# Two one-hot dispatch tables of a mixture of experts, built choice by choice on VectorE

### What does this kernel compute?

```python
x = x + 0.5 * ffn(layernorm(x)); x = x + attn(layernorm(x)); x = x + 0.5 * ffn(layernorm(x))
# in ffn, behind its attention, t = normalised tokens (2048 x 256)
probs = softmax(t @ gate_w.T); topv, topi = top_k(probs, 6); topv = topv / sum(topv)
routed = sum over the 6 experts e of topv[e] * (silu(t @ eg_w[e].T) * (t @ eu_w[e].T)) @ ed_w[e].T
shared = (silu(t @ sg_w.T) * (t @ su_w.T)) @ sd_w.T
out = x + routed + shared
```

### What was edited?

hot_a and hot_b are both made by VectorE, in two instructions per choice: a comparison of a row of 16-bit numbers with one f32 scalar per partition, for hot_b followed by a multiplication with the token's number. The second table is 64 columns wide, of which 63 are multiplied. GpSimd's subtraction and ScalarE's two activations are gone. There are 6 buffers of the tables instead of 4, and in each step the shared expert's part stands ahead of the tables.

```diff
-ZG, AHEAD, YO, HOT, BACK = 8, 6, 4, 4, 8
+ZG, AHEAD, YO, HOT, BACK = 8, 6, 4, 6, 8
...
-        in_tile = over("in_tile", [P, TILES, TOPK], F16)
+        in_tile = over("in_tile", [P, TILES, TOPK])
...
-        hot_e = over("hot_e", [P, HOT, TOPK, HALF_SLOTS])
-        hot_b = over("hot_b", [P, HOT, TOPK, HALF_SLOTS], F16)
+        hot_b = over("hot_b", [P, HOT, TOPK, HALF_SLOTS + 1], F16)
...
-            pool.wait_ge(where_ready, 2)
-            for t in range(TILES):
-                if t >= HOT:
-                    pool.wait_ge(b_ready, t - HOT + 1)
-                pool.tensor_tensor(hot_e[:, t % HOT, :, :], iota_tile.unsqueeze(1).to_broadcast([P, TOPK, HALF_SLOTS]),
-                                   which_tile[:, t, :].unsqueeze(2).to_broadcast([P, TOPK, HALF_SLOTS]),
-                                   ALU.subtract).then_inc(e_ready, 1)
...
             def place_tokens(t):
-                pe.wait_ge(a_ready, t + 1)
-                pe.wait_ge(b_ready, t + 1)
+                pe.wait_ge(hot_ready, t + 1)
...
-                if t >= PLACE_AFTER:
-                    name_tokens(2 * (t - PLACE_AFTER))
...
             def hot(t):
                 if t >= HOT:
                     dve.wait_ge(hot_used, t - HOT + 1)
-                dve.tensor_tensor(hot_a[:, t % HOT, :, :], iota[:, :].unsqueeze(1).to_broadcast([P, TOPK, P]),
-                                  in_tile[:, t, :].unsqueeze(2).to_broadcast([P, TOPK, P]),
-                                  ALU.is_equal).then_inc(a_ready, 1)
+                for j in range(TOPK):
+                    dve.tensor_scalar(hot_a[:, t % HOT, j, :], iota[:, :], in_tile[:, t, j:j + 1], None, ALU.is_equal)
+                    last = dve.tensor_scalar(hot_b[:, t % HOT, j, :], iota[:, 0:HALF_SLOTS + 1], which_tile[:, t, j:j + 1],
+                                             token_id[:, t:t + 1], ALU.is_equal, ALU.mult)
+                last.then_inc(hot_ready, 1)
...
             shared_part(8)
+            hot(4)
+            hot(5)
             for t in range(9, TILES):
-                if 2 * t - 13 < TILES:
-                    hot(2 * t - 14)
-                    hot(2 * t - 13)
                 shared_part(t)
+                if 2 * t - 11 < TILES:
+                    hot(2 * t - 12)
+                    hot(2 * t - 11)
                 if t == 13:
                     count_experts()
```

More of the change, by code:

```diff
@@ L1280, in moe_phase @@
         reach_done, one_hots_done = sem("reach_done"), sem("one_hots_done")
-        e_ready, e_abs = sem("e_ready"), sem("e_abs")
-        a_ready, b_ready, hot_used = sem("a_ready"), sem("b_ready"), sem("hot_used")
+        hot_ready, hot_used = sem("hot_ready"), sem("hot_used")
         experts_ready, rows_ready = sem("experts_ready"), sem("rows_ready")
@@ L1466, in place_tokens @@
             def place_tokens(t):
-                pe.wait_ge(a_ready, t + 1)
-                pe.wait_ge(b_ready, t + 1)
+                pe.wait_ge(hot_ready, t + 1)
                 for j in range(TOPK):
-                    last = pe.matmul(id_ps[:, t // HALF, 0:HALF_SLOTS], hot_a[:, t % HOT, j, :], hot_b[:, t % HOT, j, :],
+                    last = pe.matmul(id_ps[:, t // HALF, 0:HALF_SLOTS], hot_a[:, t % HOT, j, :], hot_b[:, t % HOT, j, 0:HALF_SLOTS],
                                      start=t == 0 and j == 0, stop=t % HALF == HALF - 1 and j == TOPK - 1,
@@ L1613, in halve @@
                     act.activation(y[:, t, :], y[:, t, :], ACT.Copy, scale=0.5).then_inc(halved, 1)
[L1615 to L1624, removed]
             for t in range(HALF):
```

### What did one profiled run look like?

How to read it: one execution, slowest core, us unless ns; L and a number is a source line. 1 busy time by engine, 2 the same in 40 slices (tenths; PEclk the granted TensorE clock), 3 DMA queues, 4 the chain that set the end, 5 groups by cost and what they waited for, 6 DMA issues and landing times. The chain is left out here.

```text
span 3337.9 us, 60933 instructions
## 1 busy us (share of the span) xinstructions
PE 2970.9 (89%) x18248; PEld 2577.3 (77%) x18248; DVE 2029.3 (61%) x5416; ACT 1793.1 (54%) x4653; POOL 1548.1 (46%) x1910
## 2 busy tenths in 40 slices
PE   6999999997799908999999998699999999779991
PEld 4888888886688806888878887588888888668881
DVE  6555555548455637777777777555555555745563
ACT  4555555545455506666666675455555555445550
POOL 2535353443336666565665665123232332233675
PEclk9999999999999958999999999799999999989995
DMA  2202021112635530000000000000000000263453
GB/s 73 86 14 90 21 76 34 63 56 85 265 114 148 144 100 20 1 20 8 17 11 4 17 1 1 26 14 14 14 14 14 14 1 1 85 249 115 145 169 101
DMA packets 121610, 204.09 MB, mean 61 GB/s; under 512 B 22338, under 2 KB 94660, under 8 KB 114884
## 3 DMA queue, kind: packets, MB, share of 16 engines
q0 software_dynamic: 26752, 91.55, 9.1%
q1 hardware_dynamic: 58096, 75.23, 6.6%
q10 hardware_dynamic: 36436, 33.19, 3.0%
HBM read 140.13 MB, written 59.78 MB: 60 GB/s over the span
## 5 line engine op out<-in xcount | busy, mean ns | idle before, releaser
L556 POOL TENSOR_TENSOR f2at_e<-f2at_e,f2at_rden 128x512 f32<-128x512 f32 (+3 forms) x256 | 176.3, 720 | 478.0 <-DVE f2at_rden L998 478.0
L556 POOL TENSOR_TENSOR f1at_e<-f1at_e,f1at_rden 128x512 f32<-128x512 f32 (+3 forms) x256 | 176.3, 718 | 367.0 <-DVE f1at_rden L998 367.0
L556 POOL TENSOR_TENSOR aa_e<-aa_e,aa_rden 128x512 f32<-128x512 f32 (+3 forms) x256 | 212.4, 857 | 173.6 <-DVE aa_rden L1005 173.6
L829 ACT ACTIVATE f2at_e<-f2at_s_ps,f2at_nmax 128x512 f32<-128x512 f32 (+3 forms) x256 | 132.9, 525 | 126.9 <-DVE f2at_nmax L972 126.8
L829 ACT ACTIVATE f1at_e<-f1at_s_ps,f1at_nmax 128x512 f32<-128x512 f32 (+3 forms) x256 | 132.9, 525 | 126.3 <-DVE f1at_nmax L972 126.3
L989 DVE CUSTOM_DVE_ANT_0 aa_e<-aa_s_ps,block_mask 128x512 f32<-128x512 f32 (+3 forms) x256 | 115.6, 489 | 123.8 <-PE aa_s_ps L82 123.8
L1353 POOL DMA_INDIRECT f2m_zg<-zrows,f2m_rows x126 | 121.1, 961 | 131.0 <-PE f2m_bank L1480 76.0
L1353 POOL DMA_INDIRECT f1m_zg<-zrows,f1m_rows x126 | 120.6, 957 | 128.9 <-PE f1m_bank L1480 79.5
L972 DVE TENSOR_REDUCE f2at_nmax<-f2at_s_ps 128x1 f32<-128x512 f32 (+3 forms) x256 | 113.3, 484 | 100.6 <-PE f2at_s_ps L682 100.5
L972 DVE TENSOR_REDUCE f1at_nmax<-f1at_s_ps 128x1 f32<-128x512 f32 (+3 forms) x256 | 113.3, 484 | 99.9 <-PE f1at_s_ps L682 99.8
L1015 DVE TENSOR_TENSOR f1at_pt_lo<-f1at_t_ps,f1at_pt_hi 128x384 fp32r<-128x384 f32 (+1 forms) x192 | 103.7, 596 | 95.1 <-ACT f1at_pt_hi L847 95.1
(11 more groups left out here) (489 smaller groups left out, 12110.8 us busy)
## 6 DMA issues: line engine op xcount, KB each, us to landing
wsplit<-f1at_split_cut POOLq DMA_DIRECT2D x16, 1088.0 KB, 5.3
f1m_ws<-wsplit SPq DMA_DIRECT2D x16, 1088.0 KB, 10.1
f2m_ws<-wsplit SPq DMA_DIRECT2D x16, 1088.0 KB, 10.1
yrows<-f1m_yo ACTq DMA_DIRECT2D x126, 128.0 KB
yrows<-f2m_yo ACTq DMA_DIRECT2D x126, 128.0 KB
f1at_split_raw<-wraw_in POOLq DMA_DIRECT2D x18, 608.0 KB, 6.3
wshared<-f1at_split_cut POOLq DMA_DIRECT2D x2, 1088.0 KB, 5.0
f1m_sh<-wshared SPq DMA_DIRECT2D x1, 2176.0 KB, 7.8
```

The source lines that it names most:

```text
L556: last = pool.tensor_tensor(w, w, rden[:, n % 2, int(linear), i:i + 1].to_broadcast([P, WIDTH[i]]), ALU.mult)
L829: last = act.activation(e[:, buf, E_AT[i]:E_AT[i] + WIDTH[i]], s_ps[:, (SU * n + unit) % S_BANKS, start:start + WIDTH[i]], ACT.Exp, bias=n ...
```

### How fast was the old version?

| what | before |
|---|---|
| median of three runs | 3342.7 us (3340.86 to 3343.28) |
| profiled execution, its span | 3339.5 us, 3337.9 us |
| busy share of the span: PE, DVE, ACT, POOL | 89%, 61%, 54%, 46% |
| a steady table step in f2m (start of the gating at L1692 to the next) | 5.34 us |
| PE busy, ACT busy in 2907.40 to 2912.70 us | 4.05 us, 2.95 us |
| in the chain that ended last, by line: ACT hot_b L1623, ACT hot_e L1618 | under 1% of the span each |
| DVE tensor_scalar without per-partition scalar, f32 in SBUF: 4 columns, 512 columns (median) | 171 ns, 427 ns |
| DVE count of experts L1813, POOL expert table L1379 (f2m) | 2.24 us, 3.34 us |

### Faster or slower?

About level: a run takes 0.27% more time than it did.

The changed kernel took 3351.1 us (median of ten runs, 3346.24 to 3360.33) against 3342.56 us for the kernel before (ten runs beside it): ratio 1.0027, 95% interval 1.0017 to 1.0037, so 8.5 us slower. The profiled execution has a span of 3349.5 us, 11.6 us more than the span before.

The account below looks back on a forecast made before the run. VectorE, at 5.75 us per step, was to bound both mixture stages; tables, shared parts, reach, count, tail and GpSimd waiting made about 57 us against 50.1, 7 us more per stage, 14 in all: 3357 us, range 3346 to 3367.

Parts of the forecast that it names:

- the shared part: VectorE's work in each double step besides the tables: 1.23 us, 9.8 us over eight steps.
- all eight double steps: Mixture-stage steps that build and use the tables; before the change each was taken as a steady 5.34 us.
- ScalarE's chain: ScalarE's naming chain in the mixture stages, said to pace the eight double steps before the change, 5.34 us each.
- the expert count: A separate term of each mixture stage's forecast stretch: 2.7 us.
- The price per instruction: VectorE's cost per choice: 0.167 us first table, 0.211 us second; 12 x 0.378 = 4.5 us per pair.
- GpSimd's expert table: A 3.3 us GpSimd operation, now beside the fifth and sixth tables; may hold VectorE some 2 us.
- the tail: From the last gating to the slot rows' end: at most 6.8 us, should shorten by one or two.
- the discount: The one or two us by which the stretch after the last gating should shorten.
- reach: A separate term of each mixture stage's forecast stretch: 2.3 us.
- The strongest way to the other side: Fixed part hidden, TensorE's 4 us sets the step, 8 x 1.35 us saved in two stages, 3321 us; faster: chance 0.13.
- the fixed part: Width-independent cost of a small VectorE operation: about 0.135 us with one per-partition scalar, 0.195 us with two.

### Why was the prediction right, and where it was not?

The prediction said that VectorE would become the limit of both mixture stages and the kernel end at 3357 us, 3346 to 3367. It ended at 3351.1 us, slower, for the stated reason, but two of its steps were off, and their errors partly cancel: it undersized the mixture stages by 4 us and did not see a gain of 7.6 us elsewhere. That it came within 6 us is in part luck; without that gain the kernel would have ended at about 3359 us (an estimate), still inside the range.

- **The main cause.** Both dispatch tables as 24 small VectorE instructions per step cost 4.43 us, where the old comparison cost VectorE 1.8 to 2.7 us; with the shared part a step is 5.66 us instead of 5.34, and VectorE is busy for 55.4 of the 59.1 us from the first table to the slot rows (50.1 us before). With half of the choices left out the step fell to 3.44 us and the first stretch to 41.4 us, 17.7 us less where the instructions removed cost 17.8. The new order had no part in it: with the order alone the kernel took 3340.9 us, ratio 0.9995 (0.9984 to 1.0006).
- **Where the cost lies.** The prediction took all eight double steps to be paced by ScalarE's chain at 5.34 us. Only the later ones were: in the first stage the first three pairs took 2.4 to 3.8 us before, at VectorE's own pace, and lost 8.4 us together, 2.15 us of it to GpSimd, while the four steady steps behind them lost 1.4 us and the step with the expert count gained 0.8 us. The forecast did not suffer, because it added up the new stretch as a whole and took the old one as measured; eight times the difference of the steady steps would have given 2.6 us instead of 9.
- **The price per instruction** was forecast from two f32 operations with one and two per-partition scalars as 0.167 and 0.211 us; the trace shows 0.164 and 0.208. Width is not what counts: a second table has half the columns of a first and costs more. It has a second scalar and a second operation, and no run tells the two apart.
- **GpSimd's expert table** was forecast to hold VectorE for some 2 us; one comparison took 2.40 us instead of 0.25, and with the expert table moved behind all the others the two stretches lost 4.1 us together. It was a collision moved, not a new one: before, the expert table made an operation of VectorE take 3.26 us that takes 0.22 us after.
- **The first step that missed is the tail.** It was to shorten by one or two us; it took 6.9 and 7.8 us from the last gating to the slot rows, as before (6.8 and 7.9). ScalarE's part of it did go (2.5 us busy before, 0.5 after), but TensorE stood idle for 6.2 us behind VectorE's last tables and expert count (1.6 us before), and then ran the two tails at a mean granted clock of 0.69 and 0.55 of full speed, partly at the lower of its two levels, 1.2 GHz, against 1.00 and 0.66 before: as many matmuls took 4.7 and 5.7 us instead of 3.5 and 4.8. At a like clock the new tail is the shorter one (6.9 us at 0.69 against 7.9 us at 0.66). That the clock took the saving is read from these rows; no run varied it alone. The sum slipped as well: the prediction's own terms add up to 59.9 us without the discount and to 57.9 to 58.9 with it, and it wrote 57. Measured, first stage: 35.4 of tables, 9.9 of shared parts, 2.2 of reach, 2.6 of count, 2.2 of waiting for GpSimd and 6.9 of tail, together 59.1 us before rounding. The cost was 9 us per stage, 18 us in all, not 14.
- **The second is that the rest of the program was taken as fixed.** The middle layer, whose code is the same, fell from 860.9 to 853.3 us and gave back 7.6 of the 18 us. What moved it is VectorE instructions added ahead of it: 80 idle one-column memsets per mixture stage in the kernel before, and nothing else, brought the layer to 854.2 us and the kernel to 3338.0 us, ratio 0.9978 (0.9968 to 0.9988). Against that kernel the change costs 1.0027 / 0.9978 = 1.0049, about 16 us (an estimate from two ratios, each good to 0.001), close to what the stages show. With the added instructions six pauses of VectorE, 0.27 us each, disappear from the layer; what made the pauses is not shown.
- **The strongest way to the other side** was that the fixed part hides behind neighbouring instructions. It doesn't: the starts of neighbours stand 0.16 and 0.21 us apart, with 128 and with 64 columns, close to the price forecast with the fixed part in full.

### What carries over to other kernels?

Price a replacement of one wide operation by many narrow ones from the distance between starts of back-to-back instructions of the same form (same number of per-partition scalars), and add up the engine that receives the work over the whole stretch; freeing two other engines is worth nothing if neither sets the end afterwards. Compare step by step too: a steady step 0.3 us longer hid that the first three steps had been far from steady. When a change alters the number of instructions of an engine, compare the untouched stages too, and time a control that only adds idle instructions: here that control moved the kernel by 7 us, nearly as much as the change did (8.5 us), the other way. A small VectorE operation beside GpSimd work can cost what is left of the GpSimd operation (2.40 instead of 0.25 us beside one of 3.34 us), so place such work where VectorE has none.

### What did the runs show of the hardware?

- Instructions of one stage changed the time of a later, untouched one. With 80 or 176 extra VectorE instructions per mixture stage five kernels had a middle layer of 852.8 to 854.2 us and none of the unexplained 0.27 us pauses; the two with the old count had 860.9 and 864.3 us and six pauses each. The pauses came at one instruction, in pairs that repeat every 205 us. The Trainium skill's page "Runtime: NRT & Kernel Launch" (section "Instruction fetch mechanics") says that an engine's program is fetched in blocks of 256 instructions while it runs, with the cost of a boundary mostly hidden. A boundary that wanders over a sensitive place would fit the pauses; no run here shows the fetch itself, and no other number of instructions that brings the pauses back was tried, so the cause stays open.
- A short pause can cost more than itself where two engines start work at nearly the same moment: 0.27 us made one two-input operation 0.70 us longer (1.39 against 0.69 us), because GpSimd had started in between.
- TensorE's granted clock fell to 0.88 in the first stage's stretch of the change (1.00 before), where it waited for VectorE. In the steps, which VectorE set, that cost nothing that can be seen. In the tail it did: after 6.2 us of idling TensorE's granted clock was 0.52 for 3.4 us, near the lower level of 1.2 GHz, and its matmuls of 256 columns started 0.21 us apart instead of 0.12.
